# A two-block graph kernel: first weights ahead of the constants, four staging buffers, and identity products in TensorE's first waits

## The chip, the cores and the metric

The kernel runs on one core of a Trainium2 chip. The metric is the device time of one execution in microseconds (us). It is given as the median of several runs; a trace of one execution, taken by the hardware profiler, shows where the time went. The engines are TensorE (PE, with its weight loads as PEld), VectorE (DVE), ScalarE (ACT), GpSimd (POOL) and SyncE (SP), which here issues all transfers.

## The reference

For each of 32 graphs of 256 nodes with 384 features the reference runs two layers of a graph network and then a 12-head masked attention, each followed by a residual and a normalisation. Cut to what the change touches:

```python
for l in range(2):                                   # graph network, per graph
    m_left, m_right = h @ W_left[l].T, h @ W_right[l].T
    u = combine(h @ m_left.T, h @ m_right.T) / sqrt(384)   # by the adjacency's triangles
    e = exp(u) * adj
    ctx = (e / (e.sum(-1, keepdims=True) + 1e-10)) @ (h @ W_lin[l].T + b_lin[l])
    h = relu(layer_norm(ctx, ln_a[l], ln_b[l]))
x = norm(x + h)
q, k, v = x @ Wq + bq, x @ Wk + bk, x @ Wv + bv      # then masked softmax attention, 12 heads
x = norm(x + attention(q, k, v, adj))
```

## The kernel before

**Tiling.** Feature and node dimensions are cut into blocks of 128. Nine weight matrices of 384 x 384 (three for each layer, then query, key and value) stay in SBUF for the whole run, each as a high part `w_hi` in the rounded format fp32r and a remainder `w_lo`. Every large product is a `split_matmul` of three fp32r matmuls: high by high, high by low, low by high. Such products run as projections `project(layer, f)`: f = 0, 1, 2 write two blocks each of the left and right sides (18 matmuls of 256 columns), f = 3, 4 the rows of the linear part (9 matmuls of 384 columns each).

**Order.** The program is a software pipeline written out by hand for each engine. `body` holds the attention of graph t and the graph network of graph n = t + 1, interleaved. `bodies` runs it first with no attention (`gat=False`, graph network of graph 0 alone), then once with both, then 29 times in a loop, then twice more for the end. Engines meet through semaphores alone; each engine runs its list in order, so an instruction that waits holds back all behind it on its engine.

**The opening.** SP issues graph 0's transposed features `xt`, then the weights in turn. A weight lands in one of two staging buffers, `raw`, which are the later `scores` and `probs` tiles (weight m in buffer m % 2). ScalarE copies it to `w_hi` (`weight(m)`, raising `w_hi_ready`), and VectorE subtracts that from the staged weight to give `w_lo` (raising `w_lo_ready`); then the buffer is free, and SP may load weight m + 2. After weight 1 SP issues graph 0's two adjacency loads and seven small constants (biases, scales, beta), and weight 2 behind them. Weights 0, 1 and 2 are split before the first body; `first_weight(m)` splits the others at fixed places of the first body, in ScalarE's and VectorE's lists.

**The first body on TensorE.** `project(0, 0)` needs weight 0 split, `project(0, 1)` and `(0, 2)` weight 1, `project(0, 3)` weight 2. ScalarE copies each result (`m_diag`, `m_hi`), and VectorE subtracts (`m_lo`). `bilinear(0, 0)` and `(0, 1)` multiply them with the features; its diagonal part is a plain fp32 product of 128 columns. Masks and exponentials follow on VectorE, ScalarE and GpSimd, then `context(0, i)`; VectorE takes its statistics in `context_stats`, where `b_lin` is read, GpSimd raises to a power, and VectorE normalises; `transpose_hidden` transposes the result on TensorE with the identity `ident`, ScalarE applies scale, shift and relu, VectorE splits it, and layer 1 begins with `project(1, 0)`. PSUM bank 7 (`PV_BANK`) serves the attention's value products and is unused in the first body.

**The code.** The functions that the diff touches and what calls them:

Of the kernel before, what the change touches and what calls it, by code (L numbers as in the profile page):

```python
# [31 lines left out]
B, S, D = 32, 256, 384  # L32
# [3 lines left out]
P = 128  # L36
SC = S // P
DC = D // P
# [6 lines left out]
MATS = WV + 1  # L45
# [63 lines left out]

def pt_copied(h):  # L110

    if h in PT_ON_VECTOR:
        return "pt_dve", PT_ON_VECTOR.index(h) + 1
    return "pt_act", h + 1 - sum(g < h for g in PT_ON_VECTOR)
# [8 lines left out]
def two_block_kernel(nc, x, xt, adj, adjt, w_gnn, b_lin, ln_a, ln_b, ln_cols, w_qkv, bqk_cols, bv, beta, out):  # L123
    ctx = ExitStack()
    with ctx:
# [63 lines left out]
        raw = [scores, probs]  # L189
# [3 lines left out]
        w_loaded = [sem("w_loaded_even"), sem("w_loaded_odd")]  # L193
# [63 lines left out]
        def _(sp):  # L257
# [31 lines left out]

            load_xt(0)  # L290
            for m in range(MATS):
                if m >= 2:
                    sp.wait_ge(w_lo_ready, m - 1)
                src = w_gnn[m // 3, m % 3] if m < WQ else w_qkv[m - WQ]
                dst = raw[m % 2][:].rearrange("p a b c -> p (a b c)")[:, 0:DC * D]
                sp.dma_start(dst.rearrange("p (c o) -> p c o", o=D),
                             src.rearrange("(c p) o -> p c o", p=P)).then_inc(w_loaded[m % 2], 16)
                if m == 1:
                    load_adj(0)
                    load_adjt(0)  # L300
                    for dst, src in ((b_lin_bc[:], b_lin.partition_broadcast(P)),
                                     (ln_a_bc[:], ln_a.partition_broadcast(P)),
                                     (ln_b_bc[:], ln_b.partition_broadcast(P)),
                                     (bv_bc[:], bv.partition_broadcast(P)),
                                     (beta_bc[:], beta.partition_broadcast(P)),
                                     (ln_col[:], ln_cols), (bqk_col[:], bqk_cols)):
                        sp.dma_start(dst, src).then_inc(const_loaded, 16)
# [22 lines left out]
        def _(pe):  # L330
# [12 lines left out]
            def node_rows(dst, mat, chunk, hi, lo):  # L343

                cols = slice(chunk * P, chunk * P + P)
                for k in range(DC):
                    last = split_matmul(dst, hi[:, k, cols], lo[:, k, cols],
                                        w_hi[:, mat, k, :], w_lo[:, mat, k, :], k == 0, k == DC - 1)
                return last

# [40 lines left out]
            def body(t, n, gat, gnn, more, older):  # L391
# [144 lines left out]
                context(0, 1)  # L536
                query_key(1)
# [3 lines left out]
                transpose_hidden(1)  # L541
                values(1)
# [27 lines left out]
                head_scores(9)  # L570
                context(1, 0)
# [9 lines left out]
            pe.wait_ge(ident_ready, 1)  # L581
            pe.wait_ge(consts_ready, 1)
# [9 lines left out]
        def _(act):  # L592
            def weight(m):
                act.wait_ge(w_loaded[m % 2], 16 * (m // 2 + 1))
                flat = raw[m % 2][:].rearrange("p a b c -> p (a b c)")[:, 0:DC * D]
                if m == WQ:
                    nc.scalar.mul(flat, flat, float(HD) ** -0.5).then_inc(q_scaled, 1)
                    act.wait_ge(q_scaled, 1)
                nc.scalar.activation(w_hi[:, m, :, :].rearrange("p c o -> p (c o)"), flat, ACT.Copy)\
                    .then_inc(w_hi_ready, 1)  # L600
# [174 lines left out]
        def _(dve):  # L775
# [41 lines left out]
            def weight(m):  # L817

                dve.wait_ge(w_hi_ready, m + 1)
                flat = raw[m % 2][:].rearrange("p a b c -> p (a b c)")[:, 0:DC * D]  # L820
# [3 lines left out]
            def body(t, n, gat, gnn, more, older):  # L824
# [233 lines left out]
                query_key(0)  # L1058
                context_stats(0)
                first_weight(4)  # L1060
                if not gat:
                    dve.wait_ge(const_loaded, 16 * 7)
                    dve.wait_ge(bias_scaled, 1)
# [205 lines left out]
```

## Time and profile before

| what | us |
|---|---|
| median of 3 runs | 1847.32 |
| runs | 1844.68, 1847.32, 1849.12 |
| span of the profiled execution | 1845.7 |
| TensorE busy in it | 1771.3 (96%) |
| VectorE busy | 1414.3 (77%) |
| ScalarE busy | 1049.6 (57%) |
| GpSimd busy | 520.4 (28%) |

The span runs from the first to the last instruction of the execution that was profiled; its device time is not listed apart from its span, which lies inside the range of the three runs and 1.6 us below their median. Busy shares are averages over an opening, a long loop and an end, which have different limits; a busy TensorE also need not be at full pace, since its clock has two levels. So the stretch that a change touches is read by itself, from the instructions in order of time. There each line has a start, a duration, engine, line, tiles and shapes, and in brackets how long the engine stood idle before it and what ended that. A transfer has landed at the latest when the first instruction that waited for it begins.

### The profile page before, as it was taken

How to read it: one execution, taken by the hardware profiler on the slowest of the kernel's cores; microseconds unless marked ns; L12 is line 12 of the kernel's file. 1: busy time of each engine (PE TensorE's matmuls, PEld its weight loads, DVE VectorE, ACT ScalarE, POOL GpSimd, SP SyncE). 2: the span in 40 equal slices, each digit the busy share in tenths (PEclk: the TensorE clock that was granted, in tenths of full speed). 3: DMA queues.
4: the chain of work that ended last, by engine and by line, in shares of the span. 5: the costliest groups of instructions: out<-in, count | busy, mean ns of one | idle time of the engine just before them, and what ended most of it. 6: DMA issues, size and time to landing. Idle time of an engine off the chain costs nothing.

```text
span 1845.7 us, 47276 instructions
## 1 busy us (share of the span) xinstructions
PE 1771.3 (96%) x14016; PEld 1659.1 (90%) x14016; DVE 1414.3 (77%) x4397; ACT 1049.6 (57%) x3052; POOL 520.4 (28%) x710
## 2 busy tenths in 40 slices
PE   5999999999999999999999999999999999999985
PEld 5999999999999999999999999999999999999973
DVE  4778778778778778778778778778778778777773
ACT  3366655566655566655566655566655566655554
POOL 2222223232223232223232223232223232223212
PEclk8999999999999999999999999999999999999986
DMA  4223232223232223232223222223222223222212
GB/s 141 74 62 89 74 82 60 67 69 88 74 82 59 68 70 88 74 81 60 68 70 88 74 80 60 68 71 88 74 76 63 68 71 88 74 75 63 68 47 67
DMA packets 132124, 136.75 MB, mean 74 GB/s; under 512 B 21632, under 2 KB 119680, under 8 KB 132096
## 3 DMA queue, kind: packets, MB, share of 16 engines
q1 hardware_dynamic: 132096, 136.41, 27.7%
q8 instruction: 14, 0.23, 0.0%
q14 instruction: 14, 0.11, 0.0%
HBM read 48.24 MB, written 12.58 MB: 33 GB/s over the span
## 4 chain that ended last, share of the span: by engine, by line
PE 91%; DVE 4%; ACT 2%; issue 1%; SPq 1%; DMA 1%; POOL 0%; POOLq 0%; DVEq 0%; ACTq 0%
PE psum L333 22%; PE psum L335 21%; PE psum L334 21%; PE psum L362 8%; PE psum L378 5%; PE psum L434 5%; PE psum L506 4%; PE psum L387 1%; PE psum L463 1%; PE psum L474 1%; DVE lin_lo_sb L854 1%; ACT lin_hi_sb L632 1%; ACT pvt_sb L611 1%; DMA scores_sb<-w_gnn 0%; SPq L275 0%
## 5 line engine op out<-in xcount | busy, mean ns | idle before, releaser
L690 ACT ACTIVATE probs_sb<-scores_sb,neg_max_sb 128x256 f32<-128x256 f32 x768 | 381.3, 499 | 92.5 <-DVE neg_max_sb L1022 92.3
L1022 DVE CUSTOM_DVE_ANT_0 scores_sb<-psum,amask_sb 128x256 f32<-128x256 f32 x768 | 291.5, 420 | 124.3 <-PE psum L506 119.3
L333 PE MATMUL psum<-act_hi_sb,w_hi_sb 128*128 128x256 f32 x1152 | 338.8, 294 | 9.6 <-DVE w_lo_sb L822 8.1
L335 PE MATMUL psum<-act_hi_sb,w_lo_sb 128*128 128x256 f32 x1152 | 327.7, 284 | 0.0
L334 PE MATMUL psum<-act_lo_sb,w_hi_sb 128*128 128x256 f32 x1152 | 327.7, 284 | 0.0
L333 PEld LDWEIGHTS psum<-act_hi_sb,w_hi_sb 128*128 128x128 f32 x1152 | 222.6, 193 | 22.8 <-issue 22.8
L605 ACT ACTIVATE probs_t_sb<-psum 128x512 f32<-128x512 f32 x320 | 186.0, 591 | 90.2 <-PE psum L362 81.2
L362 PE MATMUL psum<-ident_sb,probs_sb 128*128 128x128 f32 x1536 | 231.2, 277 | 3.7 <-ACT probs_sb L690 2.2
L334 PEld LDWEIGHTS psum<-act_lo_sb,w_hi_sb 128*128 128x128 f32 x1152 | 222.8, 193 | 0.0
L335 PEld LDWEIGHTS psum<-act_hi_sb,w_lo_sb 128*128 128x128 f32 x1152 | 222.4, 193 | 0.0
L362 PEld LDWEIGHTS psum<-ident_sb,probs_sb 128*128 128x128 f32 x1536 | 180.5, 142 | 13.3 <-ACT probs_sb L690 9.1
L679 ACT ACTIVATE qk_sb<-psum,bqk_col_sb 128x256 fp32r<-128x256 f32 x192 | 80.6, 471 | 194.5 <-PE psum L335 194.5
L1133 POOL TENSOR_TENSOR act_lo_sb<-xt_raw_sb,act_hi_sb 128x768 fp32r<-128x768 f32 x32 | 60.1, 1877 | 433.2 <-DVE act_hi_sb L815 430.1
L333 PE MATMUL psum<-x1t_hi_sb,w_hi_sb 128*128 128x256 f32 x576 | 163.0, 283 | 0.2 <-DVE x1t_lo_sb L993 0.2
L335 PE MATMUL psum<-x1t_hi_sb,w_lo_sb 128*128 128x256 f32 x576 | 162.9, 283 | 0.0
L334 PE MATMUL psum<-x1t_lo_sb,w_hi_sb 128*128 128x256 f32 x576 | 162.9, 283 | 0.0
L506 PE MATMUL psum<-qk_stack_sb 96*128 96x256 f32 x768 | 156.6, 299 | 1.9 <-DMA qk_stack_sb<-qk_sb 1.4
L1002 DVE SCALAR_TENSOR_TENSOR qk_sb<-psum,bqk_col_sb,qk_sb 128x256 fp32r<-128x256 f32 x192 | 84.1, 479 | 90.4 <-ACT qk_sb L679 86.9
L690 ACT ACTIVATION_READ_ACCUMULATOR probs_sb<-scores_sb,neg_max_sb 128x1 f32 x768 | 145.0, 189 | 0.0
L333 PE MATMUL psum<-w_hi_sb,act_hi_sb 128*128 128x384 f32 x384 | 138.8, 362 | 3.8 <-DVE w_lo_sb L822 3.1
L506 PEld LDWEIGHTS psum<-qk_stack_sb 96*128 96x128 f32 x768 | 119.2, 191 | 16.7 <-issue 13.6
L854 DVE TENSOR_TENSOR m_lo_sb<-psum,m_hi_sb 128x512 fp32r<-128x512 f32 x192 | 127.4, 678 | 5.8 <-ACT m_hi_sb L629 5.8
(107 smaller groups left out, 4602.7 us busy)
## 6 DMA issues: line engine op xcount, KB each, us to landing
qk_stack_sb<-qk_sb SPq DMA_DIRECT2D x1152, 64.0 KB, 2.0
xt_raw_sb<-xt SPq DMA_DIRECT2D x32, 384.0 KB, 3.2
x_rows_sb<-x SPq DMA_DIRECT2D x32, 384.0 KB, 3.1
out<-o_sb SPq DMA_DIRECT2D x32, 384.0 KB, 2.5
adj_rows_sb<-adj SPq DMA_DIRECT2D x32, 256.0 KB, 2.7
adjt_rows_sb<-adjt SPq DMA_DIRECT2D x32, 256.0 KB, 2.7
scores_sb<-w_gnn SPq DMA_DIRECT2D x3, 576.0 KB, 4.1
probs_sb<-w_gnn SPq DMA_DIRECT2D x3, 576.0 KB, 6.8
```

The source lines that it names most:

```text
L333: nc.tensor.matmul(dst, a_hi, b_hi, start=first, stop=False)
L334: nc.tensor.matmul(dst, a_hi, b_lo, start=False, stop=False)
L335: return nc.tensor.matmul(dst, a_lo, b_hi, start=False, stop=last)
L362: last = nc.tensor.transpose(ring("pt", h)[:, k * S + i * P:k * S + (i + 1) * P], probs[:, h % 3, i, k * P:(k + 1) * P], ident[:])
L378: last = nc.tensor.matmul(psum[quarter * HD:quarter * HD + HD, PV_BANK, 0:S], v[:, k, h * HD:h * HD + HD], probs_t[:, h % PT_SLOTS, k, :], ...
L434: last = nc.tensor.matmul(dst, m_diag[:, m, :], xt_raw[:, k, cols], start=k == 0, stop=k == DC - 1)
L506: last = nc.tensor.matmul(ring("qk", h)[:, i * S:(i + 1) * S], qk_stack[0:3 * HD, chunk % 2, slot, 0, i * P:(i + 1) * P], qk_stack[0:3 * H ...
L605: nc.scalar.activation(probs_t[:, h % PT_SLOTS, :, :].rearrange("p k s -> p (k s)"), ring("pt", h), ACT.Copy).then_inc(sig["pt_act"], 1)
L690: last = nc.scalar.activation(probs[:, k % 3, i, :], scores[:, k % 3, i, :], ACT.Exp, bias=neg_max[:, k, i:i + 1], scale=-1.0, accum_out=p ...
L854: nc.vector.tensor_tensor(lo, bank, hi.bitcast(F32), ALU.subtract).then_inc(sig["proj_lo"], 1)
L1002: last = nc.vector.scalar_tensor_tensor(qk[:, c, 3 * i, :], shared("qk", c)[:, i * S:(i + 1) * S], bqk_col[:, i * DC + c:i * DC + c + 1], ...
L1022: last = nc.vector.tensor_tensor_reduce(out=scores[:, h % 3, i, :], in0=ring("qk", h)[:, i * S:(i + 1) * S], in1=amask[:, i, :], scale=-1. ...
```

## The change

The first weights are loaded through four staging buffers in place of two: `scores`, `probs` and two halves of `probs_t`, each with a semaphore of its own. Weight m goes to buffer m % 4 and waits for the split of weight m - 4. SP issues weights 0, 1 and 2 right after `xt`, then the two adjacency loads, weight 3, the seven constants, and then weights 4 to 8. VectorE's wait for the constants is moved from behind weight 4 to ahead of `context_stats(0)`. TensorE multiplies the identity by itself into PSUM bank 7, where nobody reads it: 13 times at the program's start, ahead of its wait for VectorE's fills; in the first body alone 20 times ahead of `transpose_hidden`, 5 times behind it, and 7 times ahead of `context(1, 0)`.

```diff
-        raw = [scores, probs]
+        staged = probs_t[:].rearrange("p a b c -> p (a b c)")
+        raw = [scores[:].rearrange("p a b c -> p (a b c)")[:, 0:DC * D],
+               probs[:].rearrange("p a b c -> p (a b c)")[:, 0:DC * D],
+               staged[:, 0:DC * D], staged[:, DC * D:2 * DC * D]]
...
-        w_loaded = [sem("w_loaded_even"), sem("w_loaded_odd")]
+        w_loaded = [sem(f"w_loaded{slot}") for slot in range(STAGING)]
...
+            def load_weight(m):
+
+                if m >= STAGING:
+                    sp.wait_ge(w_lo_ready, m - STAGING + 1)
+                src = w_gnn[m // 3, m % 3] if m < WQ else w_qkv[m - WQ]
+                sp.dma_start(raw[m % STAGING].rearrange("p (c o) -> p c o", o=D),
+                             src.rearrange("(c p) o -> p c o", p=P)).then_inc(w_loaded[m % STAGING], 16)
+
             load_xt(0)
-            for m in range(MATS):
-                if m >= 2:
-                    sp.wait_ge(w_lo_ready, m - 1)
...
-                if m == 1:
-                    load_adj(0)
-                    load_adjt(0)
...
+            for m in range(3):
+                load_weight(m)
+            load_adj(0)
+            load_adjt(0)
+            load_weight(3)
+            for dst, src in ((b_lin_bc[:], b_lin.partition_broadcast(P)),
...
+                sp.dma_start(dst, src).then_inc(const_loaded, 16)
+            for m in range(4, MATS):
+                load_weight(m)
...
+            def keep_clock(times):
+
+                for _ in range(times):
+                    nc.tensor.matmul(psum[:, PV_BANK, 0:P], ident[:], ident[:], start=True, stop=True)
...
                 context(0, 1)
+                if not gat:
+                    keep_clock(20)
                 query_key(1)
...
                 transpose_hidden(1)
+                if not gat:
+                    keep_clock(5)
                 values(1)
...
                 head_scores(9)
+                if not gat:
+                    keep_clock(7)
                 context(1, 0)
...
             pe.wait_ge(ident_ready, 1)
+            keep_clock(13)
             pe.wait_ge(consts_ready, 1)
...
-                act.wait_ge(w_loaded[m % 2], 16 * (m // 2 + 1))
+                act.wait_ge(w_loaded[m % STAGING], 16 * (m // STAGING + 1))
...
                 query_key(0)
+                if not gat:
+                    dve.wait_ge(const_loaded, 16 * 7)
                 context_stats(0)
                 first_weight(4)
                 if not gat:
-                    dve.wait_ge(const_loaded, 16 * 7)
                     dve.wait_ge(bias_scaled, 1)
```

SP's list at the start of the program before; `w_gnn` are the graph network's weights, and the seven rows of L307 are the constants:

```order
L260 DMA xt_raw_sb<-xt 128x3x256 [waits u_filled]
L296 DMA scores_sb<-w_gnn 128x3x384
L296 DMA probs_sb<-w_gnn 128x3x384
L265 DMA adj_rows_sb<-adj 128x2x256 [waits masks_ready,amask_ready]
L280 DMA adjt_rows_sb<-adjt 128x2x256 [waits e_lo1]
L307 DMA b_lin_bc_sb<-b_lin 128x768
L307 DMA ln_a_bc_sb<-ln_a 128x384
L307 DMA ln_b_bc_sb<-ln_b 128x384
L307 DMA bv_bc_sb<-bv 128x384
L307 DMA beta_bc_sb<-beta 128x1
L307 DMA ln_col_sb<-ln_cols 128x6
L307 DMA bqk_col_sb<-bqk_cols 128x6
```

The same place after the change:

```order
L266 DMA xt_raw_sb<-xt 128x3x256 [waits u_filled]
L301 DMA scores_sb<-w_gnn 128x3x384
L301 DMA probs_sb<-w_gnn 128x3x384
L301 DMA probs_t_sb<-w_gnn 128x3x384
L271 DMA adj_rows_sb<-adj 128x2x256 [waits masks_ready,amask_ready]
L286 DMA adjt_rows_sb<-adjt 128x2x256 [waits e_lo1]
L301 DMA probs_t_sb<-w_gnn 128x3x384
L316 DMA b_lin_bc_sb<-b_lin 128x768
L316 DMA ln_a_bc_sb<-ln_a 128x384
L316 DMA ln_b_bc_sb<-ln_b 128x384
L316 DMA bv_bc_sb<-bv 128x384
L316 DMA beta_bc_sb<-beta 128x1
```

Weight 2 moved from behind the constants and a wait for `w_lo_ready` to the fourth place with no wait, and weight 3 ahead of the constants. (A wait shown here for a semaphore at zero is met from the start.)

TensorE's first rows before:

```order
L329 UNCONDITIONAL_BRANCH [waits barrier_Pool_Activation_PE_DVE_SP_release]
L333 MATMUL psum<-act_hi_sb,w_hi_sb 128x256 [waits xt_lo,xt_hi,w_lo_ready,consts_ready,ident_ready]
L334 MATMUL psum<-act_lo_sb,w_hi_sb 128x256
L335 MATMUL psum<-act_hi_sb,w_lo_sb 128x256
L333 MATMUL psum<-act_hi_sb,w_hi_sb 128x256
```

and after:

```order
L340 UNCONDITIONAL_BRANCH [waits barrier_Pool_Activation_PE_DVE_SP_release]
L365 MATMUL psum<-ident_sb 128x128 [waits ident_ready]
L365 MATMUL psum<-ident_sb 128x128 x12
L344 MATMUL psum<-act_hi_sb,w_hi_sb 128x256 [waits xt_lo,w_lo_ready,xt_hi,consts_ready]
L345 MATMUL psum<-act_lo_sb,w_hi_sb 128x256
```

The 13 identity products stand ahead of the first projection and wait for the identity alone.

TensorE between the end of layer 0's context (`lin_hi`, `e_lo`), the transposes of `transpose_hidden` (`c_sb`) and layer 1's first projection, before:

```order
L335 MATMUL psum<-lin_hi_sb,e_lo_sb 128x386
L463 MATMUL psum<-ident_sb,c_sb 128x128 [waits c_ready,t_ready]
L463 MATMUL psum<-ident_sb,c_sb 128x128 x3
L463 MATMUL psum<-ident_sb,c_sb 128x128 [waits proj_lo,t_ready]
L463 MATMUL psum<-ident_sb,c_sb 128x128
L333 MATMUL psum<-act_hi_sb,w_hi_sb 128x256 [waits h_lo,c_ready,w_lo_ready]
```

and after:

```order
L346 MATMUL psum<-lin_hi_sb,e_lo_sb 128x386
L365 MATMUL psum<-ident_sb 128x128 x20
L479 MATMUL psum<-ident_sb,c_sb 128x128 [waits c_ready,t_ready]
L479 MATMUL psum<-ident_sb,c_sb 128x128 x3
L479 MATMUL psum<-ident_sb,c_sb 128x128 [waits proj_lo,t_ready]
L479 MATMUL psum<-ident_sb,c_sb 128x128
L365 MATMUL psum<-ident_sb 128x128 x5
L344 MATMUL psum<-act_hi_sb,w_hi_sb 128x256 [waits h_lo,c_ready,w_lo_ready]
```

The 20 stand ahead of the wait for the normalised rows, the 5 ahead of the wait for the split hidden state; both groups wait for nothing themselves.

## Rows read from the trace of the kernel before

**Rows 1.** The page, chain of work that ended last, shares by engine.

```profile
PE 91%; DVE 4%; ACT 2%; issue 1%; SPq 1%; DMA 1%; POOL 0%; POOLq 0%; DVEq 0%; ACTq 0%
```

**Rows 2.** Timeline, TensorE, 8 to 23: start, duration, engine, line, operation [idle before, releaser].

```profile
8.15 0.55 PE L333 MATMUL psum<-act_hi_sb,w_hi_sb 128*128 128x256 f32 x1 [8.15 <-DVE w_lo_sb L822]
...
12.12 0.41 PE L333 MATMUL psum<-act_hi_sb,w_hi_sb 128*128 128x256 f32 x1
...
12.65 0.28 PE L333 MATMUL psum<-act_hi_sb,w_hi_sb 128*128 128x256 f32 x1
...
16.48 0.28 PE L335 MATMUL psum<-act_hi_sb,w_lo_sb 128*128 128x256 f32 x1
19.82 0.69 PE L333 MATMUL psum<-w_hi_sb,act_hi_sb 128*128 128x384 f32 x1 [3.06 <-DVE w_lo_sb L822]
...
22.81 0.83 PE L434 MATMUL psum<-xt_raw_sb,m_diag_sb 128*128 128x128 f32 x6
```

**Rows 3.** Timeline, the other engines, 1 to 21.

```profile
1.24 0.29 POOL L1126 TENSOR_SCALAR_AFFINE_SELECT ident_sb<-ident_sb 128x128 f32<-128x128 f32 x1 [0.24 <-POOL ident_sb L1124]
...
6.64 1.36 DVE L822 TENSOR_TENSOR w_lo_sb<-scores_sb,w_hi_sb 128x1152 fp32r<-128x1152 f32 x1 [2.16 <-ACT w_hi_sb L599]
...
9.23 1.16 ACT L599 ACTIVATE w_hi_sb<-probs_sb 128x1152 fp32r<-128x1152 f32 x1 [2.62 <-DMA probs_sb<-w_gnn]
...
10.43 1.36 DVE L822 TENSOR_TENSOR w_lo_sb<-probs_sb,w_hi_sb 128x1152 fp32r<-128x1152 f32 x1 [2.43 <-ACT w_hi_sb L599]
...
10.73 1.20 POOL L1160 TENSOR_SCALAR_AFFINE_SELECT umask_sb<-adjt_rows_sb 128x128 f32<-128x128 f32 x1 [4.30 <-DMA adjt_rows_sb<-adjt]
...
17.21 1.16 ACT L599 ACTIVATE w_hi_sb<-scores_sb 128x1152 fp32r<-128x1152 f32 x1 [6.81 <-DMA scores_sb<-w_gnn]
...
19.68 1.88 DVE L854 TENSOR_TENSOR m_lo_sb<-psum,m_hi_sb 128x512 fp32r<-128x512 f32 x3
...
20.02 0.63 ACT L629 ACTIVATE m_hi_sb<-psum 128x512 fp32r<-128x512 f32 x1
```

**Rows 4.** Stretches: from:to, length, busy of each engine, granted clock, DMA share, GB/s.

```profile
24.00:26.00 2.00, 2.00 (x19) 2.00 (x19) 0.94 (x3) 0.33 (x1) 0.00 (x0) 1.00 0.00 0
41.00:43.00 2.00, 1.66 (x8) 1.69 (x9) 2.00 (x5) 0.00 (x0) 0.00 (x0) 0.50 0.00 0
61.00:62.00 1.00, 1.00 (x5) 1.00 (x4) 0.95 (x3) 0.00 (x0) 1.00 (x1) 0.50 0.00 1
```

**Rows 5.** Timeline, VectorE, TensorE and ScalarE, 32 to 46.

```profile
32.20 0.61 DVE L896 SCALAR_TENSOR_TENSOR c_sb<-b_lin_bc_sb,psum 128x384 f32<-128x384 f32 x1
...
38.30 1.54 PE L463 MATMUL psum<-ident_sb,c_sb 128*128 128x128 f32 x6 [5.71 <-DVE c_sb L919]
...
39.51 1.47 ACT L662 ACTIVATE xt_raw_sb<-psum,ln_col_sb 128x256 f32<-128x256 f32 x3 [1.94 <-PE psum L463]
...
41.34 0.55 PE L333 MATMUL psum<-act_hi_sb,w_hi_sb 128*128 128x256 f32 x1 [1.50 <-DVE act_lo_sb L933]
...
45.56 0.38 ACT L627 ACTIVATE m_diag_sb<-psum 128x256 f32<-128x256 f32 x1 [4.57 <-PE psum L335]
```

**Rows 6.** Timeline, TensorE, 50 to 53.

```profile
50.21 0.34 PE L333 MATMUL psum<-w_hi_sb,act_hi_sb 128*128 128x384 f32 x1
...
51.77 0.83 PE L434 MATMUL psum<-xt_raw_sb,m_diag_sb 128*128 128x128 f32 x6
52.36 0.36 PE L333 MATMUL psum<-act_hi_sb,m_hi_sb 128*128 128x256 f32 x1
```

**Rows 7.** Timeline, TensorE and VectorE, 59 to 72.

```profile
59.35 0.42 PE L333 MATMUL psum<-lin_hi_sb,e_hi_sb 128*128 128x386 f32 x1 [2.36 <-DVE lin_lo_sb L854]
...
62.81 0.62 DVE L896 SCALAR_TENSOR_TENSOR c_sb<-b_lin_bc_sb,psum 128x384 f32<-128x384 f32 x1 [0.51 <-PE psum L335]
...
71.73 0.91 PE L434 MATMUL psum<-xt_raw_sb,m_diag_sb 128*128 128x128 f32 x6 [0.27 <-DVE m_lo_sb L854]
```

**Rows 8.** Instructions of one tile: line, operation, count, duration ns, first and last start.

```profile
L838 DVE TENSOR_SCALAR amask_sb<-adj_rows_sb x32: 394/418/421, 64.4 to 1780.8; 128x512 f32<-128x512 f32 x32
```

More of the change, by code:

```diff
@@ L107 @@
 PT_SLOTS = 5
+STAGING = 4
 def pt_copied(h):
@@ L288, in store @@
                 sp.dma_start(out[g].rearrange("(c p) d -> p c d", p=P), o[:]).then_inc(sig["out_stored"], 16)
-            load_xt(0)
-            for m in range(MATS):
-                if m >= 2:
-                    sp.wait_ge(w_lo_ready, m - 1)
[L294 to L297, printed above, removed]
-                if m == 1:
-                    load_adj(0)
-                    load_adjt(0)
[L301 to L307, printed above, removed]
@@ new lines, in _ @@
+            load_adjt(0)
+            load_weight(3)
+            for dst, src in ((b_lin_bc[:], b_lin.partition_broadcast(P)),
+                             (ln_a_bc[:], ln_a.partition_broadcast(P)),
+                             (ln_b_bc[:], ln_b.partition_broadcast(P)),
+                             (bv_bc[:], bv.partition_broadcast(P)),
+                             (beta_bc[:], beta.partition_broadcast(P)),
+                             (ln_col[:], ln_cols), (bqk_col[:], bqk_cols)):
+                sp.dma_start(dst, src).then_inc(const_loaded, 16)
@@ L593, in weight @@
             def weight(m):
-                act.wait_ge(w_loaded[m % 2], 16 * (m // 2 + 1))
-                flat = raw[m % 2][:].rearrange("p a b c -> p (a b c)")[:, 0:DC * D]
+                act.wait_ge(w_loaded[m % STAGING], 16 * (m // STAGING + 1))
+                flat = raw[m % STAGING]
                 if m == WQ:
@@ L819, in weight @@
                 dve.wait_ge(w_hi_ready, m + 1)
-                flat = raw[m % 2][:].rearrange("p a b c -> p (a b c)")[:, 0:DC * D]
+                flat = raw[m % STAGING]
                 hi, lo = (w[:, m, :, :].rearrange("p c o -> p (c o)") for w in (w_hi, w_lo))
```

## Prediction

> **What bounds the kernel now.** Read first the chain that ended last: TensorE holds 91% of it [rows 1]. So the loop over the graphs is a TensorE loop, and one graph takes about 55.4 us in it (a VectorE line that runs once per graph starts 32 times, from 64.4 to 1780.8) [rows 8]. The change touches nothing in the loop: all new instructions stand outside it or under `if not gat`, which is true in the first body alone. What can move is the opening, some 72 us, once. Read second TensorE's own line of time there, for each gap the time in brackets and who ended it; third the other engines in the same stretch; fourth the pace of equal matmuls, which shows the clock.
>
> In the opening TensorE waits at five places. It starts at 8.15, when weight 0 has been split; it waits 3.06 us for weight 2 until 19.82 [rows 2]; 5.71 us for the normalised context until 38.30 and 1.50 us for the split hidden state until 41.34 [rows 5]; 2.36 us for the rows of layer 1's linear part until 59.35 [rows 7]. The second price is the clock. From 8.15 to 12.12, 18 matmuls of 256 columns took 0.21 us each; from 12.65 to 16.48, 32 steps took 0.12 each [rows 2]. The windows show the two levels: granted clock 0.50 (1.2 GHz) from 41 to 43 and from 61 to 62, 1.00 (2.4 GHz) from 24 to 26 [rows 4]. (At 8.15 the pace tells the level.) After the waits of 3.06 and 5.71 us TensorE works at the low level, and within the work after the one of 2.36 it falls to it.
>
> **Part 1, weight 2 ahead of the constants.** Now SP can issue weight 2 only when weight 0 has been split (6.64 + 1.36 = 8.0), since it reuses that buffer, and behind seven constants; it lands at 17.21, when ScalarE stops waiting for it [rows 3]. ScalarE and VectorE take weight 2 ahead of the first projection's copies, so all that follows waits too: the three subtractions of the projections' low parts run from 19.68 [rows 3], and the bilinear product begins at 22.81 [rows 2].
>
> After the change weight 2 is fourth in the queue, with nothing to wait for. When will it land? Weight 1 is there at 9.23 either way (what is ahead of it is the same). In the old order the two adjacency loads follow it, 256 KB each, and are there at 10.73 [rows 3]: 512 KB in 1.5 us, so 576 KB in 1.7 and weight 2 at 10.9. The slow end is the distance of the first two weights, 10.43 less 6.64 = 3.8 us, so 13.0. I take 10.9, as that row is of transfers in the same place of the queue. Split it is 2.6 us later (1.16 on ScalarE, 1.36 on VectorE, as for weight 1 [rows 3]): 13.5, at the slow end 15.6.
>
> TensorE's line then reads so. Projection 0 starts at 8.15 as now. Projection 1 needs weight 1's split, 10.43 + 1.36 = 11.8 [rows 3], where it now starts at 12.12 behind cold work. If the clock is up by then, 36 matmuls of 0.12 end at 16.1; now the last begins at 16.48 and the next could start at 16.6. Weight 2 is split before 16.1 at both ends, so that wait goes, and with it the clock's fall. The fourth projection takes 1.56 us at the high level (50.21 to 51.77) [rows 6] where it takes 2.99 now (19.82 to 22.81) [rows 2]. So the bilinear product starts at 17.7 instead of 22.81. Its operands are there: after weight 2 ScalarE has 0.76 us per projection (from 17.21 to 20.65, less 1.16, for three) and VectorE 1.88 / 3 = 0.63 [rows 3]; the left half needs projections 0 and 1, copied by 17.0 even at the slow end, the right half starts 0.6 later, when projection 2's copies (16.3 to 17.1, low part to 17.75) are done. **Gain 5.1 us**: 0.5 from the warm start, 3.2 from the wait, 1.4 from the clock. Were the start as cold as now, 4.6.
>
> What is pushed back: the adjacency comes some 2 us later (12.5 to 15), and its masks are first read after the bilinear product, at 19 or later. The constants now come behind weight 3. Together the bytes in this stretch are the same, and weight 2, with weight 3 alone behind it, was there at 17.21 [rows 3], so I put the constants' landing at 18 to 19. VectorE's new wait for them stands ahead of the context's statistics, which begin at 32.20 now [rows 5], at 27.1 after the gain. So the wait costs nothing with 8 us of cover; beyond that cover VectorE would hold up the statistics, and TensorE's transposes with them, one for one. Weight 4 and later ones are issued sooner than now, since they wait for a split four back, not two. The two extra slots lie in `probs_t`, which no head writes before the first attention body.
>
> **Part 2, the filler.** One multiplication of the identity is a full fp32 matmul of 128 columns. Its nearest row is the diagonal product L434, of the same type and shape: three take 0.59 us at the high level (51.77 to 52.36), shown as six records [rows 6]. So 0.20 us warm and, by the ratio of the two paces, about 0.35 cold, at most 0.43 (six records at 0.21 for three). Thirteen at the start: the identity is ready at 1.53 [rows 3], cold they end by 7.1 (5.6 us), warm at 4.2; TensorE has nothing else until 8.15, so they cost nothing. Twenty take 4.0 to 4.4 us warm in a wait of 5.71; five take 1.0 to 1.1 between the transposes and 41.34; seven take 1.4 to 1.5 in a wait of 2.36. None of these waits depends on TensorE: they are ended by VectorE chains [rows 5, 7]. So each group is covered if the clock is up. At 0.40 cold they would overrun: twenty by 2.3 us, seven by 0.4, and five by some 0.4. But the twenty follow the context at once, and the clock, up at 24 to 26 [rows 4], is seen to fall only behind a wait.
>
> What the clock gives there. The transposes: ScalarE now starts on them 1.21 us after 38.30; four at half the time, 0.43 less and some of the tail, give 0.5. Projection 0 of layer 1: from 41.34 until ScalarE has it at 45.56 are 4.22 us [rows 5]; 18 matmuls at 0.12 instead of 0.21 take 1.7 off. From there ScalarE has 5 us of work in one piece ahead of the third projection's end (two projections at 0.76, three passes of 1.16 over weights 6 and 7 [rows 3]), and TensorE's next two projections, 2.1 us each, come in time for it; so no more is won there, and what was won is passed on. **Gain 2.3 us** (bounds 0.5, the transposes alone, and 2.3).
>
> The last group: context of layer 1 begins at 59.35 [rows 7], and the clock falls within it: from 61 to 62 it is 0.50 [rows 4]. At the high level TensorE is through about 1 us sooner. But VectorE takes the two halves one after the other and now waits just 0.51 us for the second, at 62.81; behind that it is busy in one piece until TensorE waits for it at 71.73 [rows 7]. So only the 0.51 counts; the rest becomes a longer wait at 71.73. **Gain 0.5 us** (bounds 0 and 0.8: there TensorE already waits 0.27, which could go as well).
>
> Sum: 5.1 + 2.3 + 0.5 = 7.9 us. Against the profiled execution: span 1845.7 to 1837.8. The span is 1.6 us below the median of the runs, 1847.32, and inside their 1844.68 to 1849.12, so I carry the difference over: **1839.4 us**.
>
> **The rivals.**
> A. *The clock falls between the transposes and layer 1's projection.* After the twenty, TensorE still has a wait of 1.3 to 1.7 us, 0.7 of transposes, the five, and 0.7 of wait. For: after the one wait of 2.36 us the clock did fall [rows 4, 7]; here the waits sum to about as much. Against: there it was one wait, here work lies between. It costs the 1.7: gain 6.2, 1841.1 us. The Trainium skill, "TensorE: Matmul & The Clock Gate", section "Part 4: PE-mode transpose", speaks for this one: it says that transposes do not engage the high clock, as they don't count as busy in the same way. By that rule the five fillers alone would hold the clock between the wait and the projection, and the time would be A's. The six transposes of now ran in a low stretch and show nothing against it.
> B. *Weight 2 comes no earlier*, because the engines that move the data share them among all that is queued and every transfer then ends late. For: weight 1 took 3.8 us more than weight 0 where it was queued 0.5 later. Against: the adjacency, queued behind it, was there 1.5 us later. Gain 2.3 + 0.5 and little from the start: 3.0, 1844.3 us. It decides from a landing at 13.5; each us beyond costs one, until 17.2.
> C. *Weight 1 comes earlier too*, as the constants' small rows no longer follow at once. If it landed 2 us sooner, projection 1 would start when a warm projection 0 ends, at 10.3 instead of 11.8: gain 9.4, 1837.9 us.
> D. *Slower: the loop keeps the stagger with which it is entered.* TensorE comes to 71.73 earlier relative to VectorE. If every graph kept a wait of it, 0.4 us in each of the 29 graphs of the loop, that would be 11.6, more than the gain by 3.7: 1851 us; from 0.27 us per graph on there is no gain left. Against: TensorE already enters with a wait for VectorE, 0.27 us, and then holds 91% of the chain [rows 1, 7]; no such wait is carried along.
>
> **How the numbers follow.** Forecast 0.58, A 0.20, B 0.07, C 0.10, D 0.03, and 0.02 that nothing moves. About 0.2%, 3.7 us, is what a measurement of this kernel can tell from no change. The forecast, A and C are beyond that (0.88); B stands at 3.0, mostly inside; one hundredth of A goes there with the scatter. So faster 0.87, same 0.10, slower 0.03. The range covers the forecast, A and C with the runs' scatter of some 2 us on either side of a median: 1836.5 to 1842.8.
>
> **What would show it.** Weight 2 landing by 13 and no gap ahead of the fourth projection; the bilinear product starting near 17.7; VectorE's statistics not waiting for a constant; TensorE's filler ending before each wait does; layer 1's projection 0 at 0.12 us per matmul; a longer wait at what is now 71.73; the loop's step as before. Wrong if projection 0 starts later than 8.2, if the filler's last record comes after its wait's releaser, or if the loop's step moves.

## The result, and the profile after

The changed kernel takes 1840.5 us (median of 9 runs, 1837.31 to 1842.55); the kernel before, run beside it, takes 1845.42 us (9 runs, 1843.81 to 1849.12). The ratio is 0.9967 [0.9957, 0.9977] (in brackets the 95% interval), which is 6.1 us less, 4.2 to 7.9 by the interval; the two medians differ by 4.9.

TensorE's opening after the change, from its timeline (start, duration, engine, line, operation, idle before and releaser):

```profile
1.59 5.74 PE L365 MATMUL psum<-ident_sb 128*128 128x128 f32 x26 [1.59 <-POOL ident_sb L1150]
8.32 0.35 PE L344 MATMUL psum<-act_hi_sb,w_hi_sb 128*128 128x256 f32 x1 [0.99 <-DVE w_lo_sb L845]
...
11.31 0.39 PE L344 MATMUL psum<-act_hi_sb,w_hi_sb 128*128 128x256 f32 x1 [0.60 <-DVE w_lo_sb L845]
...
15.72 0.34 PE L344 MATMUL psum<-w_hi_sb,act_hi_sb 128*128 128x384 f32 x1
...
17.29 0.83 PE L450 MATMUL psum<-xt_raw_sb,m_diag_sb 128*128 128x128 f32 x6
```

The 3.06 us of idle ahead of the fourth projection [rows 2] are gone, and the bilinear product begins at 17.29 instead of 22.81. The 13 products (26 records) end 0.99 us ahead of the first projection, which starts at 8.32 (8.15 before [rows 2]) and at the high pace: it is over by 10.71, 0.60 us ahead of 11.31, where it took until 12.12 before. The other engines in the same stretch, and VectorE's first statistics:

```profile
8.70 1.17 ACT L622 ACTIVATE w_hi_sb<-probs_sb 128x1152 fp32r<-128x1152 f32 x1 [1.92 <-DMA probs_sb<-w_gnn]
10.32 1.17 ACT L622 ACTIVATE w_hi_sb<-probs_t_sb 128x1152 fp32r<-128x1152 f32 x1 [0.45 <-DMA probs_t_sb<-w_gnn]
...
11.52 1.36 DVE L845 TENSOR_TENSOR w_lo_sb<-probs_t_sb,w_hi_sb 128x1152 fp32r<-128x1152 f32 x1 [0.26 <-ACT w_hi_sb L622]
...
11.90 1.12 POOL L1184 TENSOR_SCALAR_AFFINE_SELECT umask_sb<-adjt_rows_sb 128x128 f32<-128x128 f32 x1 [5.30 <-DMA adjt_rows_sb<-adjt]
...
26.70 0.61 DVE L919 SCALAR_TENSOR_TENSOR c_sb<-b_lin_bc_sb,psum 128x384 f32<-128x384 f32 x1
```

Weight 2 is there at 10.32 (17.21 before, [rows 3]), weight 1 at 8.70 (9.23), the adjacency at 11.90 (10.73). The statistics, with the moved wait ahead of them, follow the work before them without a gap. At the end of layer 0 and the start of layer 1, TensorE and ScalarE:

```profile
26.95 4.63 PE L365 MATMUL psum<-ident_sb 128*128 128x128 f32 x40
32.77 0.88 PE L479 MATMUL psum<-ident_sb,c_sb 128*128 128x128 f32 x6 [1.19 <-DVE c_sb L942]
33.48 1.28 PE L365 MATMUL psum<-ident_sb 128*128 128x128 f32 x10
35.35 0.36 PE L344 MATMUL psum<-act_hi_sb,w_hi_sb 128*128 128x256 f32 x1 [0.59 <-DVE act_lo_sb L956]
...
37.89 0.39 ACT L650 ACTIVATE m_diag_sb<-psum 128x256 f32<-128x256 f32 x1 [2.89 <-PE psum L346]
```

The waits of 5.71 and 1.50 us [rows 5] are now 1.19 and 0.59, since identity products fill them; both still end with VectorE's rows. The stretches of these places, with the granted clock in the column before the last two:

```profile
8.30:10.50 2.20, 2.18 (x18) 2.20 (x18) 0.60 (x1) 1.35 (x2) 0.00 (x0) 1.00 1.06 375
...
33.00:35.00 2.00, 1.76 (x16) 1.57 (x14) 0.72 (x3) 1.48 (x3) 0.00 (x0) 1.00 0.94 345
35.00:37.00 2.00, 1.65 (x13) 1.62 (x14) 2.00 (x5) 0.00 (x1) 0.00 (x0) 1.00 0.01 3
51.00:54.00 3.00, 2.15 (x12) 2.07 (x12) 2.96 (x5) 0.46 (x1) 1.71 (x1) 1.00 0.38 87
```

It is 1.00 (2.4 GHz) in all of them; for the last two, 0.50 stood in the corresponding places before [rows 4]. The first row shows nothing by this column, which reads 1.00 at the start of the kernel before too:

```profile
9.00:10.00 1.00, 1.00 (x7) 1.00 (x7) 0.00 (x0) 0.77 (x1) 0.00 (x0) 1.00 1.15 353
```

There the matmuls took 0.21 us each [rows 2], so at the start the pace alone tells the level. The last part of the opening, TensorE, GpSimd and VectorE:

```profile
48.91 1.72 PE L365 MATMUL psum<-ident_sb 128*128 128x128 f32 x14
51.85 0.42 PE L344 MATMUL psum<-lin_hi_sb,e_hi_sb 128*128 128x386 f32 x1 [1.21 <-DVE lin_lo_sb L877]
...
52.29 2.87 POOL L1157 TENSOR_TENSOR act_lo_sb<-xt_raw_sb,act_hi_sb 128x768 fp32r<-128x768 f32 x1 [20.95 <-DVE act_hi_sb L838]
...
54.71 0.60 DVE L919 SCALAR_TENSOR_TENSOR c_sb<-b_lin_bc_sb,psum 128x384 f32<-128x384 f32 x1
...
55.26 0.35 PE L344 MATMUL psum<-act_hi_sb,w_hi_sb 128*128 128x256 f32 x1 [1.05 <-issue]
...
63.61 0.91 PE L450 MATMUL psum<-xt_raw_sb,m_diag_sb 128*128 128x128 f32 x6
```

VectorE's 0.51 us of waiting [rows 7] is gone. TensorE has a new wait, 1.05 us at 55.26. The profile names no releaser for it, but in the program `project(0, 0)` waits for GpSimd's subtraction for the next graph, which ends at 52.29 + 2.87 = 55.16; in all nine traces with this wait of 1.05 to 1.07 us TensorE starts 0.10 us after the subtraction's end. The line that runs once per graph, in the view of its tile:

```profile
L861 DVE TENSOR_SCALAR amask_sb<-adj_rows_sb x32: 394/420/421, 56.2 to 1773.6; 128x512 f32<-128x512 f32 x32
```

and the shares of the chain that ended last, from the page:

```profile
PE 91%; DVE 4%; ACT 2%; issue 1%; DMA 1%; SPq 0%; POOL 0%; POOLq 0%; DVEq 0%; ACTq 0%
```

The loop is entered 8.1 us earlier than in [rows 8]. From the first of these masks to the last are 1717.3 us instead of 1716.4, and from there to the end 63.7 instead of 64.9. So in this pair of traces the span falls by 8.1 - 0.9 + 1.2, shown as 1845.7 to 1837.2.

### The profile page after: what moved, and what is told of

The parts are those of the page before. It is cut to its first block, busy times and chain, and to the rows that moved or that the text cites. A ratio compares the mean times of both kernels' runs of the same rounds, so it can differ in the third digit from the quotient of the medians.

```text
span 1837.2 us, 47457 instructions
## 1 busy us (share of the span) xinstructions
PE 1775.5 (97%) x14106; PEld 1664.2 (91%) x14106; DVE 1414.3 (77%) x4397; ACT 1050.5 (57%) x3052; POOL 520.7 (28%) x710
## 4 chain that ended last, share of the span: by engine, by line
PE 91%; DVE 4%; ACT 2%; issue 1%; DMA 1%; SPq 0%; POOL 0%; POOLq 0%; DVEq 0%; ACTq 0%
PE psum L344 22%; PE psum L346 21%; PE psum L345 21%; PE psum L378 8%; PE psum L394 5%; PE psum L450 5%; PE psum L522 4%; PE psum L403 1%; PE psum L490 1%; PE psum L479 1%; DVE lin_lo_sb L877 1%; ACT lin_hi_sb L655 1%; ACT pvt_sb L634 1%; SPq L281 0%; DMA probs_sb<-w_gnn 0%
```

## The experiments

**The theory and its rivals.** Theory: weight 2's place in the queue moves the bilinear product; the fillers keep the clock high in layer 1's start and cost nothing under VectorE's waits. Rivals: one of the two parts does it all; it is the buffer, not the place, that counts; the fillers have a price; single groups of them do nothing.

The table holds what the traces of all runs show: when ScalarE begins on weight 2, when the bilinear product of layer 0 begins, the time from there until ScalarE takes layer 1's first projection, the time from there to the first mask of the per-graph line (the entry into the loop), and that entry itself. The first five columns come from one trace each; the ratio is of the run times to those of the kernel before, run on the same chip.

| kernel | weight 2 | bilinear | to layer 1 | to entry | entry | ratio |
|---|---|---|---|---|---|---|
| before, rows shown ahead | 17.21 | 22.81 | 22.75 | 18.80 | 64.36 | |
| before_again | 16.13 | 20.41 | 22.73 | 18.81 | 61.95 | |
| before_third | 15.43 | 19.71 | 22.76 | 19.24 | 61.71 | |
| changed kernel | 10.32 | 17.29 | 20.60 | 18.35 | 56.24 | 0.9967 [0.9957, 0.9977] |
| after_again | 10.64 | 17.66 | 20.59 | 18.35 | 56.60 | 0.9977 [0.9967, 0.9987] |
| stage_only | 10.61 | 17.93 | 22.71 | 19.16 | 59.80 | 0.9990 [0.9982, 0.9999] |
| fill_only | 16.08 | 21.74 | 20.70 | 18.16 | 60.60 | 0.9994 [0.9986, 1.0003] |
| old_order | 17.00 | 22.64 | 20.59 | 18.36 | 61.59 | 0.9999 [0.9990, 1.0008] |
| no13 | 10.99 | 18.82 | 20.59 | 18.35 | 57.76 | 0.9967 [0.9957, 0.9978] |
| no20 | 9.99 | 16.95 | 21.04 | 18.35 | 56.34 | 0.9976 [0.9966, 0.9985] |
| no5 | 10.17 | 17.17 | 21.47 | 18.48 | 57.12 | 0.9979 [0.9968, 0.9989] |
| no7 | 10.53 | 17.56 | 20.59 | 19.31 | 57.46 | 0.9978 [0.9969, 0.9987] |
| twice20 | 10.92 | 17.91 | 23.64 | 18.35 | 59.90 | 0.9984 [0.9975, 0.9993] |
| end_fill | 11.05 | 18.04 | 20.58 | 18.35 | 56.97 | 0.9953 [0.9939, 0.9966] |

**before_again, before_third: the kernel before, traced twice more.** No edit.

> The kernel before, unchanged, profiled a second time. The first trace of it had a mean granted clock of 0.983, while the executions timed since have 0.983 to 0.988 and the slower of them the lower clock. Theory 1 (the sum was made against an execution that was colder than most): with a clock of 0.985 or more here, the loop is entered 1 to 3 us earlier than the 64.4 us of the first trace, or the end after the last mask is shorter than 64.9 us, and the stretches at low clock are fewer or shorter. Theory 2 (the executions differ in the loop): the opening takes 64.4 us again and the step per graph differs by 0.05 us or more.

> The kernel before, profiled a third time. The first two traces entered the loop at 64.4 and 62.0 us, the clock having fallen in the wait for weight 2 in the first alone. If that fall is a matter of the single execution, the loop is entered somewhere from 61.5 to 64.5 us, late where the stretch behind that wait is at the low clock and early where it isn't; a time outside of that would need another cause.

TensorE and ScalarE in before_again, timeline:

```profile
16.13 1.17 ACT L599 ACTIVATE w_hi_sb<-scores_sb 128x1152 fp32r<-128x1152 f32 x1 [6.13 <-DMA scores_sb<-w_gnn]
...
18.74 0.44 PE L333 MATMUL psum<-w_hi_sb,act_hi_sb 128*128 128x384 f32 x1 [1.20 <-DVE w_lo_sb L822]
...
20.41 0.83 PE L434 MATMUL psum<-xt_raw_sb,m_diag_sb 128*128 128x128 f32 x6
```

The wait for weight 2 was 1.20 us in this execution (1.21 in before_third) instead of 3.06, and behind it the clock stayed up: the stretch 17 to 20 has 1.00, 20 to 22 too, where the first trace has 0.50 from 20 to 22. Weight 2 landed 1.1 and 1.8 us sooner than in the first trace, and the fourth projection ran in 1.67 us, not 2.99. So one kernel opens in 61.7 to 64.4 us, and the trace that the sum was made against is the longest of three. The mean entry is 62.67.

**after_again: the changed kernel once more.** No edit.

> The changed kernel once more, beside the kernel before on this chip, to have a second trace of it and the times of the two and of the variants from one chip. If its opening has no low stretch in any execution, the loop is entered at 56.2 to 57.2 us again, and what still scatters by 4 to 5 us is the end after the last mask (62.5 to 65 us so far). If the opening scatters too, 58 or later is to be seen.

The opening repeats within 0.4 us, and that difference is weight 1's, which landed at 8.70 and 9.07: in all seven traces with the early loads and the 13 products the bilinear product begins 8.58 to 8.60 us after weight 1 has landed (8.35 to 9.45). With both, the entry is 6.25 us earlier than the mean of before: that alone would make a ratio of 0.9966; measured were 0.9967 and 0.9977.

**stage_only: buffers, order and the moved wait, without the identity products.**

```diff
-            keep_clock(13)
...
-                    keep_clock(20)
...
-                    keep_clock(5)
...
-                    keep_clock(7)
```

> The four staging buffers, the new order of the loads and the moved wait, without any identity product. My theory (two separate gains): weight 2 is on the chip by about 10.3 as in the changed kernel, the fourth projection follows the third with no gap, and the bilinear product starts at 17.5 to 18 (22.81 before). The clock then falls in the 5.7 us wait for the normalised context and again late in the opening, as before, so layer 1 is as slow as before: the statement that opens the loop is 4.6 to 5 us earlier than before, and the time is 4 to 5 us under the kernel before. Rival (the early weight is worth nothing without a warm clock): bilinear product later than 20, time within 2 us of before.

Measured: 1843.0 us beside 1844.19, 1.8 us less by the ratio. Against the expected time this is a miss: less was won. TensorE at layer 1's start in it:

```profile
33.38 1.54 PE L479 MATMUL psum<-ident_sb,c_sb 128*128 128x128 f32 x6 [5.68 <-DVE c_sb L935]
...
36.42 0.55 PE L344 MATMUL psum<-act_hi_sb,w_hi_sb 128*128 128x256 f32 x1 [1.50 <-DVE act_lo_sb L949]
```

Weight 2 lands as in the changed kernel, but transposes and projection run at the low level as before, and the two later columns of the table read as before. Its entry is 2.87 us earlier than the mean of before, which makes 0.9984, inside the interval. The expected time was reckoned against the first trace of before alone.

**fill_only: the identity products in the kernel before, loads as they were.**

```diff
+                    nc.tensor.matmul(psum[:, PV_BANK, 0:P], ident[:], ident[:], start=True, stop=True)
...
+                    keep_clock(20)
...
+                    keep_clock(5)
...
+                    keep_clock(7)
...
+            keep_clock(13)
```

> The kernel before with the four groups of identity products (13, 20, 5, 7) and nothing else. My theory: the wait for weight 2 stays at some 3 us and the clock falls in it, so the bilinear product starts no more than 0.5 us earlier; from the transposes on the clock holds, which gives 2.3 us in layer 1 and 0.5 at its context: 2.5 to 3.3 us under the kernel before. Rival (the products cost what they bring, by running into what follows them): within 1 us of before or above it.

Measured: 1843.12 us beside 1844.19; the interval includes no change, so the 2.5 to 3.3 us expected are missed. From the bilinear product on, the trace reads nearly as the changed kernel's (20.70 and 18.16). But ahead of it:

```profile
18.69 0.69 PE L333 MATMUL psum<-w_hi_sb,act_hi_sb 128*128 128x384 f32 x1 [2.23 <-DVE w_lo_sb L834]
...
21.74 0.93 PE L439 MATMUL psum<-xt_raw_sb,m_diag_sb 128*128 128x128 f32 x6
```

Weight 2 landed at 16.08 as in before_again. TensorE, at the high pace earlier, was done earlier, waited 2.23 us instead of 1.20, and had the fourth projection at the low pace: the bilinear product began 1.3 us later than in before_again. So with the late load the 13 products at the start only lengthened the wait, and the clock fell in it.

**old_order: four buffers and fillers, the loads in the old order.**

```diff
-            for m in range(3):
+            for m in range(2):
                 load_weight(m)
...
-            load_weight(3)
...
-            for m in range(4, MATS):
+            for m in range(2, MATS):
                 load_weight(m)
```

> The changed kernel with its four buffers and all identity products, but with the loads in the old order: adjacency and the seven constants ahead of weights 2 and 3. If the place in the queue is what matters, weight 2 lands at 15.5 to 17 though it waits for no buffer, the wait ahead of the fourth projection comes back as 2 to 3 us, and the time is 3 to 5 us above the changed kernel. If the buffer was what held weight 2, it lands by 13 and the time equals that of the changed kernel within 1 us.

Measured: 1843.47 us beside 1844.19, no difference. ScalarE and TensorE:

```profile
17.00 1.16 ACT L621 ACTIVATE w_hi_sb<-probs_t_sb 128x1152 fp32r<-128x1152 f32 x1 [7.60 <-DMA probs_t_sb<-w_gnn]
...
19.61 0.69 PE L343 MATMUL psum<-w_hi_sb,act_hi_sb 128*128 128x384 f32 x1 [4.20 <-DVE w_lo_sb L844]
```

With a buffer that is free from the start, weight 2 still lands at 17.00. It is the place behind the adjacency and the constants that delayed it, not the buffer. The trace of before shows it too, in SP's issues of the last constant and of weight 2 (SPq is SP issuing):

```profile
7.82 0.43 SPq L307 DMA_DIRECT2D bqk_col_sb<-bqk_cols  x1
8.29 0.43 SPq L296 DMA_DIRECT2D scores_sb<-w_gnn  x1
```

Weight 0 was split at 8.0 [rows 3], before SP came to weight 2. SP's issues of the seven constants run from 3.43 to 8.25. The changed kernel issues weight 2 at 2.35, so 5.9 us of the 6.9 by which it lands sooner are in the issue; how much the constants' own bytes add was not tried. The wait in old_order is 4.20 us, longer than in any trace of before, again since TensorE is done sooner.

**no13, no20, no5, no7: each leaves out one group of identity products.** The edit is one line each:

```diff
-            keep_clock(13)
```

> The changed kernel without the 13 identity products at the start. My theory: projection 0 runs at 0.21 us per matmul until about 12, projection 1 then starts at 12.2 in place of 11.3 and part of it may be cold: 0.5 to 1.5 us above the changed kernel, hard to tell from it by time alone; the trace shows the bilinear product at 17.8 to 18.8 in place of 17.3. Rival (the first products bring nothing): bilinear product at 17.3 to 17.5.

> The changed kernel without the 20 identity products ahead of the transposes. My theory: TensorE is idle for 5.8 us, the clock falls as before, the transposes run cold, the five products behind them take 0.43 us each, 2.1 in all, and may end just after the split hidden state, and layer 1's projection 0 is cold: the loop is entered 2.2 to 2.8 us later than in the changed kernel. Rival (the 13 and the early weights alone carry the clock): within 0.5 us.

> The changed kernel without the 5 identity products behind the transposes. If the six transposes do not hold the clock by themselves (the rule weighed as rival A), the clock may fall between them and layer 1's projection, which then runs at 0.21 us per matmul: ScalarE has it 1.7 us later and the loop is entered 1 to 1.7 us later. If transposes and short waits do hold it, projection 0 of layer 1 keeps 0.12 us per matmul and the loop is entered within 0.3 us of the changed kernel.

> The changed kernel without the 7 identity products ahead of layer 1's context. My theory: the clock may fall in the 3 us wait; TensorE ends the context 1 us later, VectorE waits up to 0.5 us for its second half, and the loop is entered 0 to 0.6 us later: no difference that the times can show. Rival (TensorE bounds this place): 1 us or more.

Their four ratios overlap with the changed kernel's, so the times do not tell them apart; the traces do. In no13 TensorE:

```profile
8.13 0.55 PE L344 MATMUL psum<-act_hi_sb,w_hi_sb 128*128 128x256 f32 x1 [8.13 <-DVE w_lo_sb L844]
...
13.89 0.30 PE L346 MATMUL psum<-act_hi_sb,w_lo_sb 128*128 128x256 f32 x1
```

The pace is 0.21 us until 13.9, and the bilinear product begins 1.3 us later than the mean of the two traces of the changed kernel. Of this 0.5 is weight 1, which landed at 9.41, and 0.8 the slow pace. In stage_only, which has no such products either, the low pace ended at 11.5 and cost 0.3 (bilinear product 8.90 us after weight 1 instead of 8.59). In no20:

```profile
32.40 1.54 PE L479 MATMUL psum<-ident_sb,c_sb 128*128 128x128 f32 x6 [5.68 <-DVE c_sb L940]
33.74 1.94 PE L365 MATMUL psum<-ident_sb 128*128 128x128 f32 x10
35.44 0.36 PE L344 MATMUL psum<-act_hi_sb,w_hi_sb 128*128 128x256 f32 x1
```

and its stretches:

```profile
33.80:35.00 1.20, 1.20 (x7) 1.20 (x7) 0.62 (x3) 1.20 (x3) 0.00 (x0) 0.50 0.46 170
35.40:37.00 1.60, 1.60 (x15) 1.54 (x14) 1.60 (x4) 0.00 (x0) 0.00 (x0) 1.00 0.00 0
```

The clock falls in the wait of 5.68 us, the transposes run at the low level, but it is up again when projection 0 begins, behind transposes and five products without a gap. So leaving out the twenty costs 0.44 us here, not the 2.2 to 2.8 expected. In no5:

```profile
35.23 0.36 PE L344 MATMUL psum<-act_hi_sb,w_hi_sb 128*128 128x256 f32 x1 [1.70 <-DVE act_lo_sb L954]
...
36.37 0.31 PE L346 MATMUL psum<-act_hi_sb,w_lo_sb 128*128 128x256 f32 x1
36.49 0.41 PE L344 MATMUL psum<-act_hi_sb,w_hi_sb 128*128 128x256 f32 x1
```

With a wait of 1.70 us in place of the five, projection 0 starts at the high pace and drops to the low one at 36.49; ScalarE has it 0.87 us later (1.7 expected). In no7 the wait ahead of layer 1's context is 2.77 us and nine of its matmuls run at the low pace:

```profile
52.10 0.66 PE L344 MATMUL psum<-lin_hi_sb,e_hi_sb 128*128 128x386 f32 x1 [2.77 <-DVE lin_lo_sb L875]
...
55.14 0.39 PE L344 MATMUL psum<-lin_hi_sb,e_hi_sb 128*128 128x386 f32 x1
```

The way to the entry is 0.96 us longer, above the 0 to 0.6 expected.

**twice20: forty in place of twenty.**

```diff
-                    keep_clock(20)
+                    keep_clock(40)
```

> The changed kernel with 40 identity products in place of 20 ahead of the transposes. By my price (0.22 to 0.23 us each at the high clock) they take 9.0 to 9.3 us in a wait of 5.8 us, so the transposes start 3.2 to 3.5 us later than 32.77, and the loop is entered 3 to 3.5 us later. If the products were free wherever they stand (the rival: TensorE drops what nobody reads), nothing moves.

TensorE in it:

```profile
27.55 9.09 PE L365 MATMUL psum<-ident_sb 128*128 128x128 f32 x80
36.48 0.82 PE L479 MATMUL psum<-ident_sb,c_sb 128*128 128x128 f32 x6
```

Forty take 9.09 us where twenty take 4.63, so 0.22 each. The transposes no longer wait for VectorE but for the fillers, and layer 1's first projection comes 3.0 us later. The fillers are free only as far as the wait reaches.

**end_fill: a further 46 identity products in the last body's waits.** The waits after the loop fall to the low level as well.

```diff
+                if not gnn:
+                    keep_end(6, 1)
                 if older:
                     transpose_values(1, t - 1)
...
+                    keep_end(8, 1)
...
+                    keep_end(14, 1)
                 transpose_x1(0)
```

(and 3, 4 and 4 more ahead of `transpose_head` 0, 1 and 4, and 7 after the last body, ahead of `transpose_values(1, B - 1)`.)

> The changed kernel with 46 more identity products in the waits of the last graph, where the trace of the changed kernel shows three stretches at the low clock (13.7, 10.2 and 16.5 us) in the 64 us after the last mask. If the clock is what makes the end long and what scatters the times, the low stretches shrink to the last one or vanish, the end takes 60 to 62 us in place of 63.7, and the time falls by 2 to 4 us below the changed kernel with a smaller scatter. Rival (the end is a chain of VectorE and ScalarE work): the clock holds and the time stays within 1 us.

Measured: 1836.82 us beside 1844.67, 8.7 us less by the ratio. The stretch 1770 to 1786 in the changed kernel, and the same in this one:

```profile
1770.00:1786.00 16.00, 7.40 (x56) 4.32 (x55) 12.64 (x34) 5.79 (x17) 4.00 (x6) 0.66 0.00 1
```

```profile
1770.00:1786.00 16.00, 12.32 (x115) 10.22 (x114) 12.62 (x35) 5.82 (x17) 4.19 (x6) 0.97 0.01 2
```

The clock is up where it had fallen. This version is faster than the kernel before; over the changed kernel it is likely but not shown, as the intervals overlap by 0.0009 and the two were not timed side by side. Nor does its trace say where the gain lies: from the last mask to the end it has 62.4 us, the changed kernel's two traces 63.7 and 62.3.

## Why the prediction came out as it did

**Weight 2 (landing 10.9, bilinear product at 17.7).** 10.32 and 10.64, and 17.29 and 17.66: the point of arrival was right, and so was the reading of the queue, whose order old_order shows to be the cause. **The term that failed is gain 1, 5.1 us, by its starting point.** It took 22.81 for the kernel before; two more executions give 20.41 and 19.71. The wait priced at 3.2 was 1.20 and 1.21 there, and the 1.4 for the clock did not exist, since the clock stayed up. Measured against the mean of three (20.98) the gain is 3.5 us; against the one trace it is 5.5. The median of three runs, 1847.32, was high too: the later medians of before are 1844.19 to 1845.42. That the predicted 1839.4 lies only 1.1 us from 1840.5 is luck in part: the base was 1.9 us above 1845.42, the gain 3.0 above the 4.9 between the medians, and the two errors offset each other. By the ratio the gain of 7.9 was 6.1.

**The warm start, 0.5 within gain 1.** Reckoned from weight 1's landing it is 0.8 us by no13 and 0.3 by stage_only: without the 13 the low pace lasts until 13.9 in one and 11.5 in the other (12.65 in the trace that the sum used). One sign of being wrong came up here, projection 0 later than 8.2: it starts at 8.32. The fillers are not the cause, since they end 0.99 us earlier; the three traces of before start at 8.15, 8.29 and 8.57, so the bound was too narrow.

**The pushed-back loads.** The adjacency came 1.2 us later in the first pair and 1.9 in the means (12.07 against 10.18), near the 2 reckoned, and the statistics waited for no constant. The landing of the constants themselves is not seen, since nothing waited for them.

**The fillers at no cost.** Right, with 0.22 to 0.23 us each at the high level where 0.20 was reckoned; each group ends 0.6 to 1.2 us before its wait does, and twice20 shows the price beyond that.

**Gain 2, 2.3 us.** The time from the bilinear product to layer 1's first projection falls from 22.75 to 20.60, and is 20.58 to 20.70 in every trace that has both groups at their size: 2.15 us. (The sum's two parts, 0.5 and 1.7, add up to 2.2, not 2.3.) Not foreseen was how it divides: either group alone saves most of it (no20 loses 0.44, no5 0.87).

**Gain 3, 0.5 us.** 18.80 to 18.35 in the first pair, 0.45, and 0.60 against the mean of the three traces of before; against no7 0.96, above the bound of 0.8, since in no7 the clock was low from the context's first matmul on. VectorE's 0.51 went as said. **What went wrong is where TensorE waits next:** not longer at the later bilinear product (it starts at 63.61 with no idle time) but 1.05 us at 55.26, for GpSimd's subtraction, which the prediction had not looked at.

**The rivals.** A did not come true, though the 6.1 us by the ratio lie at its 6.2: the clock is 1.00 from 33 to 37. The Trainium skill, "TensorE: Matmul & The Clock Gate", section "Part 4: PE-mode transpose", by which transposes do not engage the high clock, would explain no5, where transposes alone stand between the waits; but there the wait is 1.70 us instead of 0.59 too, so no run here tells the rule from the longer wait. B is out by the landing. C is not borne out: weight 1 landed at 8.70 and 9.07 after the change and at 9.23, 8.83 and 7.96 before, so the 0.53 us of the first pair are scatter. But this landing now sets the start of projection 1 and, 8.6 us on, of the bilinear product. D is out: the span from first to last mask is 1716.4, 1716.1 and 1716.8 in the three traces of before, 1717.3 and 1716.9 in the two after; no wait of 0.27 us per graph, which would add 7.8, is there.

**Where the rest of the expected 8 us is.** It was not lost on the way. For each timed kernel, end_fill aside, which also changes the end, the entry into its loop less the mean of before, over 1845 us, makes a ratio that lies in the measured interval (stage_only 0.9984, fill_only 0.9989, old_order 0.9994, twice20 0.9985; no20 with 0.9966 at its lower end). So the gain in the opening accounts for the gain in the time, as far as intervals of some 2 us to either side can tell, and 7.9 was too much because the opening before was shorter in two of three traces than in the one that the sum used.

## What to carry to other kernels

Before a wait is priced from one trace, trace the kernel a second time: here one opening of three was 2.5 us longer, for a late landing and the clock that fell behind it. A load's place in the queue can count more than the buffer that it waits for; and idle time of TensorE can cost twice, by the wait and by the low clock behind it, so work that only keeps it busy pays, as long as it ends before the wait does. The two belong together: alone, loads and fillers moved the entry by 2.87 and 2.07 us, together by 6.25, since fillers ahead of a late load only lengthened the wait for it.

## What the runs showed of the chip that had not been expected

The same load landed at 17.21, 16.13 and 15.43 us in three executions of one kernel, and the granted clock of the stretch from 20 to 22 was 0.50 in one and 1.00 in two. After a wait of 1.70 us the clock did not fall at once but 1.26 us into the work behind it (no5), as before in layer 1's context [rows 4, 7]. In no20 it was up again behind six transposes and five identity products without a gap. The low pace at the program's start ended at 11.5 us in stage_only and at 13.9 in no13, though the two hold the same work for TensorE there (begun at 8.38 and 8.13). GpSimd's subtraction took 2.87 us in the opening where the page's mean over 32 is 1.88; that it shares something with VectorE, which is busy at the time, was not tried. The end of the program, which only end_fill changes, took between 62.3 and 66.9 us in the 13 other traces, a wider spread than the opening of the kernel before has (61.7 to 64.4).
